# Second attention of a float32 layer stack with presplit weights, norms from square forms and a new order of its steps

### What is the reference?

```python
def _L1_attn_ref(x, wq, bq, wk, bk, wv, bv, gq, gk, w_mix, wo, bo):   # H, D = 16, 128
    scale = D ** (-0.5)
    q = _rmsnorm(x @ wq.T + bq, gq).reshape(B, L, H, D)      # norm over all 2048 columns
    k = _rmsnorm(x @ wk.T + bk, gk).reshape(B, L, H, D)
    v = (x @ wv.T + bv).reshape(B, L, H, D)
    idx = (np.arange(L)[None, :] - shifts[:, None]) % L      # 16 shifts in the sequence
    q_all = jnp.stack([q] + [jnp.roll(q, c, axis=-1) for c in CHANNEL_SHIFTS], axis=0)
    scores = jnp.einsum('cblhd,bslhd->blhsc', q_all, k[:, idx]) * scale
    mixed = jnp.einsum('blhsc,c->blhs', scores, w_mix[0])
    attn = jax.nn.softmax(mixed, axis=-1)
    out = jnp.einsum('blhs,bslhd->blhd', attn, v[:, idx]).reshape(B, L, H * D)
    return out @ wo.T + bo
```

### What was edited?

The second attention gets a function of its own, `near_attention`. The circulant, gk and the query weights are folded with the key weights' scale into one 256x128 matrix per head in the first stage (`fold_head`), where also the square forms W'W of query and key weights are added up. The folded matrices and the weights of keys, values and output are split during the 4-bit feed-forwards, which now also split in chunk one; the attention loads them already split. Norms come from the square forms in a stage ahead of the heads, for all four chunks. The inverse norm of the queries is applied as the scale of the exponential. Scores and context are products of three fp32r matmuls. Queries and keys share one PSUM bank, are made three heads ahead, and probabilities are normalised on GpSimd. The output product of the last head stands ahead of the transposes of the probabilities.

```diff
-SPLIT_STEPS = 2 * (NCH - 1) * T0
+SPLIT_FROM = 4
+SPLIT_STEPS = 2 * (NCH * T0 - SPLIT_FROM)
+M_AT, K_AT, V_AT, O_AT = 170, 186, 202, 218
...
+                def fold_head(h):
+                    g, j, bank = h // PER, h % PER, m_bank[h % 2]
+                    pe.wait_ge(head_in[g % 2], 16 * (g // 2 + 1))
+                    pe.wait_ge(circ_ready, h + 1)
+                    if h >= 2:
+                        pe.wait_ge(head_taken, h - 1)
+                    for side in range(2):
+                        for kt in range(KT):
+                            w = head_w[:, g % 2, j, side, kt * P:(kt + 1) * P]
+                            nc.tensor.matmul(form_bank[side][:, kt * HID:(kt + 1) * HID], w, head_w[:, g % 2, j, side],
+                                             start=h == 0 and kt == 0, stop=h == HEADS - 1 and kt == KT - 1)
+                            if side == 0:
+                                at = kt * (P + 1)
+                                nc.tensor.matmul(bank[:, at:at + P + 1], w, circ_g[h % 2][:], start=True, stop=True)
+                            else:
+                                nc.tensor.matmul(bank[:, 2 * P + 2 + kt:2 * P + 3 + kt], w, vec[:, 1, h:h + 1],
+                                                 start=True, stop=True)
+                    nc.tensor.matmul(bank[:, 2 * P + 4:2 * P + 5], circ_g[h % 2][:, 0:P], vec[:, 0, h:h + 1],
+                                     start=True, stop=True).then_inc(head_done, 1)
...
+                    for h in range(3 * c, 3 * c + 3):
+                        fold_head(h)
+                for h in range(3 * NCH, HEADS):
+                    fold_head(h)
...
-                with act.Fori(1, NCH) as c:
+                with act.Fori(0, NCH - 1) as c:
                     for t in range(T0):
-                        activate(c, t)
-                        expert_high(c, t)
-                        h_high_part(c, t)
+                        activate(c + 1, t)
+                        expert_high(c, t, later=1)
+                        h_high_part(c + 1, t)
...
+def near_attention(nc, k, tag, a, pieces, squares, smalls):
...
+                    for c in range(NCH):
+                        pe.wait_ge(xc_ready, c + 1)
+                        for side in range(2):
+                            if c:
+                                pe.wait_ge(prod_done, 2 * (c - 1) + side + 1)
+                            for o in range(KT):
+                                out = k.bank[2 * side + o][:]
+                                for kt in range(KT):
+                                    w = slice(o * P, (o + 1) * P)
+                                    hi, lo = form_high[:, side, kt, w], form_low[:, side, kt, w]
+                                    nc.tensor.matmul(out, hi, xc_high[:, kt], start=kt == 0, stop=False)
+                                    nc.tensor.matmul(out, hi, xc_low[:, kt], start=False, stop=False)
+                                    last = nc.tensor.matmul(out, lo, xc_high[:, kt], start=False, stop=kt == KT - 1)
+                            last.then_inc(form_done, 1)
+                        if c:
+                            pe.wait_ge(root_done, c)
+                        for side in range(2):
+                            pe.wait_ge(prod_done, 2 * c + side + 1)
+                            for t in range(TILES):
+                                for kt in range(KT):
+                                    at = side * TILES + t
+                                    last = nc.tensor.matmul(k.bank[4][:, at:at + 1], prods[:, side, kt, t * P:(t + 1) * P],
+                                                            k.mean_mat[:, 0:1], start=kt == 0, stop=kt == KT - 1)
+                        last.then_inc(sums_done, 1)
+                        pe.wait_ge(diag_done, c + 1)
+                        if c:
+                            pe.wait_ge(inv_k_done, c)
+                        nc.tensor.matmul(k.bank[5][:], k.mean_mat[:], diag[:].rearrange("p t q -> p (t q)"),
+                                         start=True, stop=True).then_inc(spread_done, 1)
...
+        def program(eng, c, prologue, step, epilogue):
+            prologue(c)
+            step(c, 0, 0, first=True)
+            step(c, 0, 1)
+            with eng.Fori(1, MH - 2) as m:
+                step(c, m, 0)
+                step(c, m, 1)
+            for m in (MH - 2, MH - 1):
+                step(c, m, 0)
+                step(c, m, 1)
+            epilogue(c)
...
+                def normalise(c, h, b):
+                    pool.wait_ge(inverted, n(c, h))
+                    for i in range(2):
+                        last = nc.gpsimd.tensor_tensor(probs[b][:, :, i], probs[b][:, :, i],
+                                                       inverse[b][:, i].unsqueeze(2).to_broadcast([P, 2, SEQ]), ALU.mult)
+                    last.then_inc(normed, 1)
+                def step(c, m, b, first=False):
+                    if ahead(m, b, 1):
+                        normalise(c, 2 * m + b + 1, 1 - b)
...
+                def product(out, w, w_low, z, z_low, start=True, stop=True):
+                    nc.tensor.matmul(out, w, z, start=start, stop=False)
+                    nc.tensor.matmul(out, w, z_low, start=False, stop=False)
+                    return nc.tensor.matmul(out, w_low, z, start=False, stop=stop)
+                def queries(c, h):
+                    pe.wait_ge(q_in, 16 * n(c, h))
+                    pe.wait_ge(k_scaled, n(c, h))
+                    for kt in range(KT):
+                        w = slice(kt * P, (kt + 1) * P)
+                        last = product(qk_bank[:], wq[:, 0, w], wq[:, 1, w], xc_high[:, kt], xc_low[:, kt], kt == 0, kt == KT - 1)
+                    last.then_inc(q_done, 1)
...
+                def scores(c, h, b):
+                    pe.wait_ge(k_ready, n(c, h) + 1)
+                    pe.wait_ge(masked, n(c, h))
+                    for s in range(2):
+                        for i in range(2):
+                            q, keys = slice(s * SEQ + i * P, s * SEQ + (i + 1) * P), slice(s * SEQ, (s + 1) * SEQ)
+                            last = product(s_ps[:, s, i * SEQ:(i + 1) * SEQ], q_high[b][:, q], q_low[b][:, q],
+                                           k_high[b][:, keys], k_low[b][:, keys])
+                    last.then_inc(scored, 1)
...
+                def turn_probs(c, m, b):
+                    pe.wait_ge(normed, n(c, 2 * m + b))
+                    if b == 0:
+                        pe.wait_ge(v_ready, nv(c, m) + 1)
+                    pe.wait_ge(pt_ready, n(c, 2 * m + b))
...
+                def context(c, m, b):
+                    pe.wait_ge(pt_ready, n(c, 2 * m + b) + 1)
+                    pe.wait_ge(o_ready, n(c, 2 * m + b))
...
+                def prologue(c):
+                    pe.wait_ge(xc_ready, X0 + c + 1)
+                    queries(c, 0)
+                    keys(c, 0)
+                    queries(c, 1)
+                    values(c, 0)
+                    scores(c, 0, 0)
+                    keys(c, 1)
+                    queries(c, 2)
+                    keys(c, 2)
+                def step(c, m, b, first=False):
+                    h = 2 * m + b
+                    if ahead(m, b, 3):
+                        queries(c, h + 3)
+                    if ahead(m, b, 1):
+                        scores(c, h + 1, 1 - b)
+                    if not first:
+                        project_out(c, h - 1, first=isinstance(h, int) and h == 1)
+                    turn_probs(c, m, b)
+                    if ahead(m, b, 3):
+                        keys(c, h + 3)
+                    context(c, m, b)
+                    if b == 1 and ahead(m, b, 1):
+                        values(c, m + 1)
...
+                def take_queries(c, h, b):
+                    act.wait_ge(q_done, n(c, h) + 1)
+                    act.wait_ge(scored, n(c, h))
+                    nc.scalar.activation(q_high[b][:], qk_bank[:], ACT.Identity, bias=b_query[:, bass.ds(h, 1)]
+                                         ).then_inc(q_high_done, 1)
...
+                def take_turned(c, h):
+                    act.wait_ge(turned, n(c, h) + 2)
+                    act.wait_ge(ctx_done, n(c, h))
+                    nc.scalar.activation(pT_high[:], t_ps[:], ACT.Copy).then_inc(pt_high_done, 1)
...
+                def prologue(c):
+                    take_queries(c, 0, 0)
+                    take_keys(c, 0, 0)
+                    take_queries(c, 1, 1)
+                    take_values(c, 0)
+                    exponentials(c, 0, 0)
+                    take_keys(c, 1, 1)
+                    take_queries(c, 2, 0)
+                def step(c, m, b, first=False):
+                    h = 2 * m + b
+                    if not first:
+                        if b == 0:
+                            take_values(c, m)
+                        take_context(c, h - 1)
+                    if ahead(m, b, 2):
```

(134 more changed lines are left out.)

365 lines of the change are left out of this document (345 added, 20 removed).

### What did one profiled run look like?

How to read it: one execution, slowest core, us unless ns; L and a number is a source line. 1 busy time by engine, 2 the same in 40 slices (tenths; PEclk the granted TensorE clock), 3 DMA queues, 4 the chain that set the end, 5 groups by cost and what they waited for, 6 DMA issues and landing times. The chain is left out here.

```text
span 3034.2 us, 47566 instructions
## 1 busy us (share of the span) xinstructions
PE 2734.2 (90%) x13056; PEld 2178.9 (72%) x13056; DVE 1782.3 (59%) x2679; ACT 1506.4 (50%) x3107; POOL 737.0 (24%) x607
## 2 busy tenths in 40 slices
PE   3799978989897999889999789989899898899998
PEld 2688757777775888568777568768677685677776
DVE  7345457777684455555555547657566575645554
ACT  2444357667674444333333366666656664333333
POOL 3500023122223200003343231221312211033433
PEclk6899989999998999889999989999999998999999
DMA  5345411011011355257777421110211110477777
GB/s 169 116 162 187 142 43 37 28 33 35 26 38 45 111 192 192 93 151 241 246 241 242 132 59 33 48 44 29 60 32 38 55 28 18 138 238 239 241 241 227
DMA packets 206755, 354.39 MB, mean 117 GB/s; under 512 B 23080, under 2 KB 52264, under 8 KB 206376
## 3 DMA queue, kind: packets, MB, share of 16 engines
q1 hardware_dynamic: 203144, 345.17, 36.4%
q10 hardware_dynamic: 3552, 8.49, 0.8%
HBM read 294.33 MB, written 59.24 MB: 117 GB/s over the span
## 5 line engine op out<-in xcount | busy, mean ns | idle before, releaser
L765 POOL TENSOR_TENSOR acted_f<-acted_f,w_all_f 128x512 f32<-128x512 f32 x222 | 288.2, 1298 | 603.5 <-ACT acted_f L842 589.3
L1711 ACT ACTIVATE probs_a<-probs_a,minus_peak_a 128x256 f32<-128x256 f32 (+1 forms) x512 | 239.2, 470 | 31.9 <-DVE minus_peak_a L1859 31.9
L1439 POOL TENSOR_TENSOR wi_low_a<-w_in_a,wi_high_a 128x256 fp32r<-128x256 f32 (+1 forms) x98 | 98.7, 1008 | 529.7 <-ACT wi_high_a L1680 529.7
L636 DVE TENSOR_TENSOR prod_f<-acted_f,banks 128x512 f32<-128x512 f32 x128 | 88.0, 687 | 235.7 <-ACT acted_f L603 235.7
L1439 POOL TENSOR_TENSOR wo_low_a<-w_out_a,wo_high_a 128x256 fp32r<-128x256 f32 x128 | 120.7, 943 | 351.5 <-ACT wo_high_a L1685 351.5
L881 DVE TENSOR_TENSOR h_tail_f<-prod_f,h_tail_f 48x512 fp32r<-48x512 f32 x111 | 142.7, 1286 | 85.9 <-ACT h_tail_f L850 85.9
L848 ACT ACTIVATE h_high_f<-prod_f 128x512 fp32r<-128x512 f32 x111 | 70.1, 632 | 241.6 <-DVE prod_f L871 235.5
L1870 DVE TENSOR_TENSOR probs_a<-probs_a,inverse_a 128x512 f32<-128x512 f32 (+1 forms) x256 | 180.8, 747 | 4.4
L786 PE MATMUL banks<-xn_low_f,gu_f 128*128 128x512 f32 (+1 forms) x444 | 174.6, 393 | 0.0
L785 PE MATMUL banks<-xn_high_f,gu_f 128*128 128x512 f32 (+1 forms) x444 | 174.5, 393 | 0.0
L787 PE MATMUL banks<-xn_high_f,gu_f 128*128 128x512 f32 (+1 forms) x444 | 173.4, 390 | 0.0
(11 more groups left out here) (328 smaller groups left out, 8024.3 us busy)
## 6 DMA issues: line engine op xcount, KB each, us to landing
gu_f<-expert_split SPq DMA_DIRECT2D x333, 256.0 KB, 3.0
dn_f<-expert_split SPq DMA_DIRECT2D x222, 256.0 KB, 3.6
expert_split<-ex_split_f SPq DMA_DIRECT2D x96, 512.0 KB, 3.0
w_all_f<-combine_rows SPq DMA_DIRECT2D x111, 256.0 KB, 3.8
ex_raw_f<-in_ffn_raw SPq DMA_DIRECT2D x96, 256.0 KB, 3.4
w_out_a<-in_attn_o SPq DMA_DIRECT2D x128, 128.0 KB, 2.1
w_qk_a<-in_attn_qk SPq DMA_DIRECT2D x64, 256.0 KB, 2.6
gu_sh_f<-expert_split SPq DMA_DIRECT2D x48, 256.0 KB, 2.9
```

What stands on the lines that cost most here:

```text
L765: nc.gpsimd.tensor_tensor(acted[i][z].unsqueeze(1), acted[i][z].unsqueeze(1), w_all[z, bass.ds(n & 1, 1)], ALU.mult).then_inc(weighted[i], 1)
L1439: nc.gpsimd.tensor_tensor(low, raw, high.bitcast(F32), ALU.subtract).then_inc(done, 1)
L1711: last = nc.scalar.activation(row, row, ACT.Exp, bias=minus_peak[b][:, i, s:s + 1], accum_out=total[b][:, i, s:s + 1])
```

### How long did it take before?

| what | value |
|---|---|
| runs, us | 3036.33, 3037.88, 3052.17 (median 3037.88) |
| profiled execution, us | 3036.03, span 3034.2, mean granted clock 0.952 |
| TensorE busy | 2734.2 us (90%) |
| VectorE busy | 1782.3 us (59%) |
| ScalarE busy | 1506.4 us (50%) |
| GpSimd busy | 737.0 us (24%) |
| DMA | 354.39 MB, mean 117 GB/s |

### Did it help?

Run time went up by 7.5%.

The changed kernel takes 3273.16 us (median of 4 runs, 3264.34 to 3284.19) against 3045.03 us before (median of 4 runs), a ratio of 1.0749 (95% interval 1.0695 to 1.0803): 228 us slower, against 67 forecast from this median (3112) or 74 from the first one. The profiled executions differ by 239.6 us (spans 3273.8 and 3034.2).

The account below looks back on a forecast made before the run. TensorE, idling 2 us a head behind a series of waits, was to set the second attention: 816 + 64 = 880 us against 809, 71 slower, plus 10 for the first stage, taken as 3112 us allowing for missed overlap; range 3055 to 3150.

Parts of the forecast that it names:

- the last three heads of each chunk: In the second attention, the end of each chunk was put at about 24 us.
- The ring through VectorE: Second attention: TensorE waits from scores(h+1) to context(h) on 5.7 us in series, so a steady head takes about 11.8 us.
- TensorE's 10.0 us: TensorE's own work per head of the second attention: matmuls 4.4 + 4.8, transposes 0.8 us.
- 10.0 and 5.7 less 3.7: A head's TensorE work, the series before its context, and TensorE's output, transposes and keys that fill that series, in us.
- The rival in which the waits overlap: Second attention: a head takes 10.0 us plus 0.3, the kernel about 3020 us, faster; chance of faster 0.08.
- A chunk: 204 forecast: Second attention: start up to first context 38 us, twelve heads 142, last three about 24; 204 a chunk, 816 for four.
- the twelve heads between: Second attention: twelve steady heads of a chunk at about 11.8 us each, 142 us.
- The stage of square forms: 64 forecast: New stage in the second attention, serial through root and spread, put at about 64 us.
- The further splitting in the feed-forwards hides under TensorE: In the 4-bit feed-forwards, the added splitting of weights was taken to cost no time.
- I add 10 us: First stage: folding sixteen heads adds fp32 matmuls at a clock of six tenths, put at 10 us.
- The correction for a model that misses overlap: Whole kernel: hand schedules miss by some per cent and tend to miss overlap, so 3112 us was taken.
- The sum by the series: Second attention 880 against 809 us, 71 slower, with 10 us more for the first stage.

### Why was the prediction wrong?

The direction was right, the size was not: 3112 us with a range up to 3150 was forecast, and the kernel takes 3273 (before 3045). The main cause of the slowdown is the second attention, 141 of the 240 us between the two profiled executions. In it a chunk of 512 tokens takes 218.6 instead of 198.2 us, 82 us in all, mainly since TensorE's context of each head waits for the low part of the turned probabilities, which VectorE makes behind mask and row peaks of the next head; the new stage of square forms ahead of the heads adds the other 59. The two 4-bit feed-forwards lost 50 us and the first stage 49. The steps of the forecast that failed are three of its terms: the feed-forwards, put at nothing (50 us measured), the first stage, put at 10 us (49), and the last three heads of each chunk, put at 24 us (32.9).

- **The ring through VectorE: right, and the largest part.** The forecast was that a head of the second attention becomes as long as a series: scores, copy and low part of queries, mask, peaks, low part of the turned probabilities, context; not TensorE's 10.0 us but 11.8. Measured: contexts of heads 4 and 8 start at 2212.70 and 2260.45, 11.94 us a head, and TensorE waits 117.6 us in all for the low part of the turned probabilities. With the two reductions to the peaks left out, 1.28 us of VectorE, a head fell to 10.8 us and a chunk from 218.6 to 198.3 us with every matmul in place. That 11.8 and 11.94 are so close is in part luck. The forecast's own terms give 12.0 (10.0 and 5.7 less 3.7); where the clock stayed full a head took 11.56 us (half of 23.11); and the rest, 0.4 us, is the lower clock behind the waits, for which the forecast had no term. The rival in which the waits overlap and a head takes 10.3 us did not come.
- **A chunk: 204 forecast, 218.6 measured (before 198.2).** The term mis-sized is the chunk's end. The last three heads were put at 24 us without a working; from the context of head 12 (2307.99) to that of head 15 (2340.86) it is 32.9 us. With no queries and keys left to make, copy (1.03 us) and low part (1.22) of the turned probabilities lie open: TensorE's wait per context grows to 2.37 us, and a wait of 1.7 us for the low part of the context ahead of the output product joins it. Without the peaks this end is as long, 32.8 us, so the peaks are not its cause. The start came out at 41 for 38, the twelve heads between at 144 for 142. That is 58 us over four chunks.
- **The stage of square forms: 64 forecast, 73.8 measured.** One chunk of it, forms, product, sums, root, reciprocal, spread, takes 15.2 us (roots at 1857.55, 1872.75, 1887.92 and 1903.12), and of the next chunk only the splitting overlaps with the spread. The granted clock is 0.69 there. It replaces 15.3 us of start, by which the first chunk was longer than the others before.
- **"The further splitting in the feed-forwards hides under TensorE": wrong, 50 us.** The engines had the room, as said. What failed is that queue order was not looked at: SyncE issues the load of a step's weights behind the store of a split piece, which waits for the step just done, so a step is as long as a DMA's landing and its splitting, 7.3 us instead of 4.1. With one more load ahead and the same splitting the kernel took 3224.4 us, 49 less, and the two feed-forwards were as long as before the change, 261.9 and 294.0 us.
- **"I add 10 us" for the folding in the first stage: wrong, 49 us.** The price had the matmuls and the clock in it, but no schedule of the stage. Leaving out the square-form matmuls of fifteen of the sixteen heads gave 8 us of the stage back, though the granted clock fell with them, from 0.79 to 0.50 between 60 and 100 us. The cause of the other 41 us stays open. By the trace engines wait for each other in order (ScalarE 46.4 us for matmuls of the folding); no run isolates that.
- **The correction for a model that misses overlap went the wrong way.** The sum by the series was 71 + 10 us and was cut to 74, and the range had 38 us above the forecast for two stages that had no schedule at all. Those two alone exceeded their terms by 89 us (50 and 39).

The piece that the change's title names, the new order, is not the main cause. With the transposes back ahead of the output product the kernel took 3264.0 us, 9 less, which the scatter doesn't tell from none, and a chunk 212.0 us, 6.6 less. The low part of the turned probabilities ahead of mask and peaks, alone, made it 3322.1 us; both moves together 3233.3 us, a chunk of 205.5 us. Where the expected gain went: a chunk's TensorE busy time did fall, from 185 in 200 to 173 in 218 us, but its idle time rose from 15 to 45 us, as weights no longer need splitting (ScalarE 127 to 94 us busy) while the copies and low parts of queries, keys and probabilities now stand in series between one matmul group and the next. The waits also cost clock: the same matmuls of a chunk were busy 173 us at a granted clock of 0.91, and 164 us at 0.96 with the peaks left out.

### What carries over to other kernels?

When a rewrite takes work off the busiest engine, write down the ring of waits of one step, through every engine's own order and every single buffer, before believing the sum of work; a queue that only issues transfers is part of it, and a load behind a store that waits for the present step has its latency open. Price the ends of a loop by themselves, as the filling work of the steady step is gone there. Test an order of operations together with its partner: here one move alone cost 49 us, and with another it gained 40.

### What did the runs show of the hardware?

Behind a wait of TensorE of 1.94 us its granted clock stood at half (0.51) in two of three cases in the second attention, and at full (1.00) in the third; that makes every second pair of heads 1.5 us longer (24.65 and 23.11 us). Over the four chunks the clock is 0.91 in the changed kernel and 0.95 with the peaks left out, where the same wait is 0.97 us and the pairs of heads alike (21.6 us); the same 3968 matmuls were busy 692 and 658 us.

An exponential with tensor operands for scale and bias is slower than with one for the bias alone. Groups of ScalarE in the second attention, before and after (busy us, mean ns):

```profile
L1711 ACT ACTIVATE probs_a<-probs_a,minus_peak_a 128x256 f32<-128x256 f32 x256 | 126.7, 497 | 29.6 <-DVE minus_peak_a L1859 29.6
```
```profile
L2459 ACT ACTIVATE probs_a<-probs_a,scaled_peak_a,q_scale_c_a 128x256 f32<-128x256 f32 x256 | 150.7, 590 | 65.7 <-DVE scaled_peak_a L2536 65.7
```

That is 93 ns more for the same size. The Trainium skill, page "ScalarE: Activation LUTs", section "What ACT_TABLE_LOAD costs", puts each per-partition pointer operand at about 93 ns, and the trace agrees.
